# Two branches in the matmul engine's program with their two paths in the other order

## The chip, the cores and the metric

The kernel runs on one core of one Trainium2 chip. The metric is the device time of one execution in microseconds. Before the change the median of three runs is 691.9 us (691.54 to 692.65). The engines of a core run their own programs beside each other and meet at semaphores: TensorE (PE for its matmuls, PEld for the loads of its weights), VectorE (DVE), ScalarE (ACT), GpSimd (POOL), and SyncE (SP), which only starts DMA transfers. [...]

## The reference, cut to what matters

Two layers of a graph network, a residual and a layer norm, on 1250 nodes of 1024 features and 40000 edges:

```python
def _sage_layer(h, edge_src, edge_dst, deg_inv, W_self, W_neigh, b):
    msg = h[edge_src]
    agg = jax.ops.segment_sum(msg, edge_dst, num_segments=h.shape[0])
    mean = agg * deg_inv[:, None]
    return h @ W_self + mean @ W_neigh + b

deg = segment_sum(ones, edge_dst); deg_inv = 1.0 / maximum(deg, 1.0)
h = relu(_sage_layer(x, src, dst, deg_inv, W_self0, W_neigh0, b0))
out = _sage_layer(h, src, dst, deg_inv, W_self1, W_neigh1, b1)
return _layernorm(x + out)
```

Here `x` is 1250 x 1024 and `src` and `dst` have 40000 entries sorted by `dst`; the weights are 1024 x 1024, everything is float32.

## The kernel before

The sum over edges is done as a product with a dense matrix of counts, A (1250 x 1250, padded to 1280): entry (s, d) is how many edges run from s to d. It is built by PE from one-hot rows in 160 groups of 250 edges (L462), copied by ACT (L675) and added up by POOL (L377). All other products are in float16, with each operand split into a high and a low half, so that three matmuls stand for one float32 product.

PE's program, in order, with the names and lines that matter:

- `node_tiles(..., 0)` (L535; its matmuls are L517): x times W_neigh0, in ten tiles of 128 nodes, with the counting matmuls between. Its loop is L526.
- `self_part` (L537, matmuls L544): W_self0 times x in eight blocks of features, with the rest of the counting; the loop is L553. One block is left over and comes last (L567).
- the first branch, L607: `neighbours(with_rest)` (L585). It sums the degrees (30 matmuls, L595), and then for each of 8 blocks of features and 3 chunks of nodes multiplies by A (`neighbour_part`, L569; 20 matmuls of L581 for each). Blocks 1 to 7 are a loop (L602). DVE divides each result by the degree and adds the self part (L1110, L1117).
- `node_tiles(..., 1)` (L614; again matmuls of L517): h times W_neigh1, a loop (L526).
- the second branch, L663: `tiles(with_rest)` (L656). For each of ten tiles 48 matmuls of h times W_self1 (L629) and 40 of A times the product before (L650). The first two tiles are written out, the other eight are a loop (L659).

Both branches ask for `nwin`, a number that the kernel computes from the edges and that each engine reads from memory. It is 1 where every group of edges touches a window of 24 neighbouring destinations and no count is too big for float16 (the common path, `with_rest=False`), and 53 else (the general path, `with_rest=True`), where A has a second, low half: the general path has the same matmuls and as many again for that half (L593, L577, L643), fed by transfers. With this case's data the trace has matmuls of L595, L581, L629 and L650 and none of L593, L577 and L643, so `nwin` is 1.

An If with an Else is built as a compare-and-branch ahead of the first body, which goes to the second body where the condition doesn't hold, and an unconditional branch at the end of the first body, over the second. Both bodies stand in the program in full. A loop ends with a compare-and-branch back to its start.

What follows the branches: after L607's paths PE waits for `pre_ready` (L612) and `h_tail_zero` (L613), then the first panel waits at L512 for h's low half and at L513 for each of the eight pieces of W_neigh1's low half, which DVE makes (L245). After L663's paths nothing follows: PE drains (L70 of a library file) and meets the other engines at the end of the block.

Of the kernel before, what the change touches and what calls it, by code (L numbers as in the profile page):

```python
# [24 lines left out]
def gnn_kernel(nc, x, src, dst, Wn0, Ws0, b0, Wn1, Ws1, b1, out):  # L25
# [44 lines left out]
    with ExitStack() as ctx:  # L70
# [162 lines left out]
        def load_weights(eng, name):  # L233
            _, buf, dram = WN[name]
            d = dram.rearrange("(k p) d -> p k d", p=P)
            for k in range(0, KT, 2):
                landed = wn0_in[k // 2] if name == "wn0" else w_in[name]
                eng.dma_start(raw(buf, k, 2), d[:, k:k + 2, :]).then_inc(landed, 16)
# [21 lines left out]
        def slice_in(eng, turn, j):  # L260

            eng.wait_ge(rest_in[j % 2], 16 * (turn * (JT // 2) + j // 2 + 1))
            return slices[:, j % 2]
# [85 lines left out]
        def _(pool):  # L349
# [29 lines left out]
            def adds(i):  # L379

                _, bases = nc.values_load_multi_w_load_instructions(
                    base_i[0:1, bass.ds(LOT * i, LOT)], engines=[pool.engine], min_val=0,
                    max_val=(NPAD - WIN) // 2, skip_runtime_bounds_check_because="clamped where it is computed")
                for r in range(LOT):
                    add(LOT * i + r, r % RING, isinstance(i, int) and i == 0 and r == 0, bases[r])
# [56 lines left out]
        def _(pe):  # L442
# [91 lines left out]
            nwin = pe.value_load(nwin_i[0:1, 0:1], min_val=1, max_val=NWIN)  # L534
# [34 lines left out]
            def neighbour_part(f, n, with_rest):  # L569
                if not isinstance(f, int):  # L570
                    pe.wait_ge(pre_ready, 3 * f + n - 2)
                for j in range(JT):
                    z = [zflat[0:TP, bass.ds((2 * f + 2 + a) * BLK + j * P, P)] for a in range(2)]
                    if with_rest:
                        r = slice_in(pe, UNITS + 3 * f + n, j)
                        for a in range(2):
                            ins = pe.matmul(ps[:, n, 0:CH[n]], z[a], r[:, 0:CH[n]], start=(j == 0 and a == 0),  # L577
                                            stop=False)
                        ins.then_inc(rest_used, 1)
                    for a in range(2):  # L580
                        ins = pe.matmul(ps[:, n, 0:CH[n]], z[a], AF[0:TP, j, CO[n]:CO[n] + CH[n]],  # L581
                                        start=(j == 0 and a == 0 and not with_rest), stop=(j == JT - 1 and a == 1))
                ins.then_inc(unit_ready, 1)

            def neighbours(with_rest):  # L585

                for n in range(3):
                    if DEG[n] < 3:
                        pe.wait_ge(self_kept, 3 * KEPT)
                    for j in range(JT):  # L590
                        if with_rest:
                            r = slice_in(pe, n, j)
                            pe.matmul(ps[:, DEG[n], 0:CD[n]], ones16[0:TP, :], r[:, 0:CD[n]], start=(j == 0),  # L593
                                      stop=False).then_inc(rest_used, 1)
                        ins = pe.matmul(ps[:, DEG[n], 0:CD[n]], ones16[0:TP, :], AF[0:TP, j, CO[n]:CO[n] + CD[n]],  # L595
                                        start=(j == 0 and not with_rest), stop=(j == JT - 1))
                    ins.then_inc(deg_ready, 1)
                neighbour_part(0, 0, with_rest)
                neighbour_part(0, 1, with_rest)
                pe.wait_ge(deg_read, 3)  # L600
                neighbour_part(0, 2, with_rest)
                with pe.Fori(1, KT) as f:  # L602
                    for n in range(3):
                        neighbour_part(f, n, with_rest)

            pe.wait_ge(A_ready, 1)
            with pe.If(nwin > 1):  # L607
                neighbours(True)
            with pe.Else():
                neighbours(False)  # L610

            pe.wait_ge(pre_ready, 3 * KT - 1)  # L612
            pe.wait_ge(h_tail_zero, 1)  # L613
# [42 lines left out]
            def tiles(with_rest):  # L656
                tile(0, 0, True, with_rest)
                tile(0, 1, True, with_rest)
                with pe.Fori(1, IT) as i:  # L659
                    for r in range(2):  # L660
                        tile(i, r, False, with_rest)

            with pe.If(nwin > 1):  # L663
                tiles(True)
            with pe.Else():
                tiles(False)

        @block.scalar
        def _(act):
# [569 lines left out]
```

## Time and profile before

| What | us |
| --- | --- |
| median of three runs | 691.9 |
| the profiled execution, own time | 688.98 |
| its span, first to last instruction | 687.3 |
| PE busy | 647.4 (94%) |
| DVE busy | 384.5 (56%) |
| ACT busy | 198.1 (29%) |
| POOL busy | 118.6 (17%) |

One execution was profiled; it took 688.98 us, of which 687.3 us lie between the first and the last instruction. Busy times are shares of that span. Matmuls are pipelined: one takes 339 to 379 ns from its start to its end, and the next starts before it has ended. So the idle time that the profile shows between two matmuls is counted from the end of the first, not from where the next would have started.

### The profile page before, as it was taken

To read this page: it belongs to the slowest core of one execution; us is meant where nothing else is said; L and a number is where in the kernel's file an instruction comes from. 1 tells how busy PE (TensorE), PEld (TensorE's weight loads), DVE (VectorE), ACT (ScalarE), POOL (GpSimd) and SP (SyncE) were. 2 spreads that over 40 slices of the span, in tenths; PEclk is the share of its full clock that TensorE was granted. 3 is DMA by queue.
4 is the path that set the end of the run, shared out by engine and by line. 5 is a ranking of instruction groups with operands and counts; after the bars stand their busy time and mean duration, and the time that the engine had idled before them with its cause. 6 is when DMAs were issued, how large, how long until landed. Compare 5 with 4: busy or idle time off the path is not lost.

```text
span 687.3 us, 11585 instructions
## 1 busy us (share of the span) xinstructions
PE 647.4 (94%) x3400; PEld 334.8 (49%) x3400; DVE 384.5 (56%) x1001; ACT 198.1 (29%) x349; POOL 118.6 (17%) x196
## 2 busy tenths in 40 slices
PE   3589989997999999999999999999899999999995
PEld 3544545543566666555555444444344444444442
DVE  7687487869977776268789855341033222323223
ACT  5472824344343444113336401231100000000000
POOL 4001336632333333100000000000041111001100
PEclk9699999999999999999999999999999999999998
DMA  8606000000000000060000510000311111110100
GB/s 320 242 1 244 2 0 0 0 1 0 1 1 2 0 0 0 3 246 1 0 0 0 195 50 1 0 0 0 94 46 47 62 61 61 61 60 32 54 31 23
DMA packets 11394, 33.42 MB, mean 49 GB/s; under 512 B 1976, under 2 KB 2136, under 8 KB 11360
## 3 DMA queue, kind: packets, MB, share of 16 engines
q1 hardware_dynamic: 11360, 32.99, 13.2%
q8 instruction: 18, 0.29, 0.2%
q14 instruction: 16, 0.13, 0.1%
HBM read 27.87 MB, written 5.12 MB: 48 GB/s over the span
## 4 chain that ended last, share of the span: by engine, by line
PE 87%; issue 4%; DVE 3%; ACT 1%; POOL 0%; POOLq 0%; DVEq 0%; ACTq 0%
PE ps L517 26%; PE ps L629 15%; PE ps L544 15%; PE ps L650 13%; PE ps L581 12%; PE ps L462 4%; PE ps L595 1%; DVE scratch L907 1%; DVE lohot L905 1%; DVE xz L940 1%; PE ps L489 1%; POOL A L377 0%; DVE ws L245 0%; PE ps L474 0%; ACT scratch L675 0%
## 5 line engine op out<-in xcount | busy, mean ns | idle before, releaser
L517 PE MATMUL ps<-wn,xz 128*128 128x512 f16 x480 | 118.0, 385 | 3.4 <-DVE wn L245 3.4
L544 PE MATMUL ps<-xz,ws 128*128 128x420 f16 (+1 forms) x576 | 114.8, 339 | 0.0
L629 PE MATMUL ps<-wn,zh 128*128 128x512 f16 x480 | 105.4, 379 | 2.1 <-issue 2.1
L907 DVE TENSOR_SCALAR scratch<-iota_q,table 125x240 f16<-125x240 f16 x320 | 104.8, 327 | 0.1
L517 PE MATMUL ps<-ws,zh 128*128 128x512 f16 x480 | 103.8, 379 | 0.0
L905 DVE TENSOR_SCALAR lohot<-iota_lo,table 125x128 f16<-125x128 f16 x320 | 88.3, 276 | 20.9 <-PE ps L462 20.2
L377 POOL TENSOR_TENSOR A<-A,scratch 128x120 int32 x160 | 72.2, 451 | 135.7 <-ACT scratch L675 104.1
L675 ACT ACTIVATE scratch<-ps 128x240 uint16<-128x240 f32 x160 | 58.6, 370 | 111.1 <-PE ps L462 88.8
L650 PE MATMUL ps<-xz,A 128*128 128x512 f16 x400 | 88.0, 379 | 0.0
L581 PE MATMUL ps<-A,zh 128*128 128x420 f16 (+1 forms) x480 | 84.7, 340 | 0.0
L629 PEld LDWEIGHTS ps<-wn,zh 128*128 (+1 forms) x480 | 46.8, 98 | 59.3 <-issue 3.1
L517 PEld LDWEIGHTS ps<-ws,zh 128*128 (+1 forms) x480 | 47.0, 98 | 56.5
L544 PEld LDWEIGHTS ps<-xz,ws 128*128 (+1 forms) x576 | 55.7, 97 | 34.3 <-ACT scratch L675 0.3
L517 PEld LDWEIGHTS ps<-wn,xz 128*128 (+1 forms) x480 | 47.1, 98 | 45.9 <-issue 6.1
L462 PE MATMUL ps<-scratch,lohot 125*128 125x240 f16 x320 | 58.9, 267 | 8.6 <-ACT scratch L675 6.5
L581 PEld LDWEIGHTS ps<-A,zh 128*128 (+1 forms) x480 | 46.9, 98 | 37.6
L650 PEld LDWEIGHTS ps<-xz,A 128*128 (+1 forms) x400 | 39.2, 98 | 47.2
L436 POOL TENSOR_TENSOR ws<-ws 128x1024 f32<-128x1024 f32 x10 | 23.5, 2350 | 194.3 <-DMA ws<-in_x 116.9
L1184 DVE SCALAR_TENSOR_TENSOR ws<-ps,S,ws 128x1024 f32<-128x1024 f32 x10 | 12.8, 1284 | 74.4 <-PE ps L629 62.0
L813 ACT ACTIVATE ln<-ln 128x1 f32<-128x1 f32 x10 | 2.0, 203 | 179.0 <-DVE ln L1200 179.0
L462 PEld LDWEIGHTS ps<-scratch,lohot 125*128 125x128 f16 x320 | 30.8, 99 | 41.0 <-DVE scratch L907 6.1
L1190 DVE SCALAR_TENSOR_TENSOR ws<-ps,dinvT,ws 128x512 f32<-128x512 f32 x20 | 15.0, 751 | 55.4 <-PE ps L650 55.4
(122 smaller groups left out, 432.4 us busy)
## 6 DMA issues: line engine op xcount, KB each, us to landing
ws<-in_L_gnn_W_neigh SPq DMA_DIRECT2D x8, 1024.0 KB, 12.8
zh<-in_x SPq DMA_DIRECT2D x9, 512.0 KB, 8.5
ws<-in_x SPq DMA_DIRECT2D x9, 512.0 KB, 3.2
out<-ws SPq DMA_DIRECT2D x18, 256.0 KB, 2.2
ws<-in_L_gnn_W_self SPq DMA_DIRECT2D x4, 1024.0 KB, 8.8
wn<-in_L_gnn_W_self SPq DMA_DIRECT2D x4, 1024.0 KB, 8.1
ws<-in_L_gnn_b SPq DMA_DIRECT2D x1, 512.0 KB, 4.7
zh<-in_x SPq DMA_DIRECT2D x1, 392.0 KB
```

Source lines behind the costliest of these rows:

```text
L377: pool.tensor_tensor(a, a, stage32[0:TP, r], ALU.add).then_inc(counts_added, 1)
L436: pool.tensor_tensor(xres[r], xres[r], b1bc, ALU.add).then_inc(xb_ready, 1)
L462: ins = pe.matmul(ps[0:TP, 8 - banks + r, 0:HN], lohot[0:EP, slot, k, :], qhot[0:EP, slot, k, :], start=(k == 0), stop=(k == CK - 1))
L517: ins = pe.matmul(ps[0:TP, 2 * r + half, :], lhs(a, k, t), w[:, k, b, half * HD:(half + 1) * HD], start=(k == 0 and a == 0 and b == 0), st ...
L544: ins = pe.matmul(ps[:, b, 0:CH[n]], ws[:, k, a, bass.ds(f * P, P)], xT[h][:, k, CO[n]:CO[n] + CH[n]], start=(k == 0 and a == 0 and h == 0 ...
L581: ins = pe.matmul(ps[:, n, 0:CH[n]], z[a], AF[0:TP, j, CO[n]:CO[n] + CH[n]], start=(j == 0 and a == 0 and not with_rest), stop=(j == JT - ...
L629: ins = pe.matmul(ps[0:TP, g + half, :], zh[:, k, a, bass.ds(t * TP, TP)], wn[:, k, b, half * HD:(half + 1) * HD], start=(k == 0 and a == ...
L650: ins = pe.matmul(ps[0:TP, g + 2 + half, :], AF[0:TP, j, bass.ds(t * TP, TP)], z1[b][:, j, half * HD:(half + 1) * HD], start=(j == 0 and b ...
L675: act.activation(stage[0:TP, r], ps[0:TP, 8 - banks + r % banks, 0:HN].rearrange("p (j w) -> p j w", j=JT), ACT.Copy).then_inc(counts_copi ...
L905: dve.tensor_scalar(lohot[0:EP, r, k, :], iota_lo[0:EP, :], lo[0:EP, b, bass.ds(row, 1)], None, ALU.is_equal)
L907: ins = dve.tensor_scalar(qhot[0:EP, r, k, :], iota_q[0:EP, :], q[0:EP, b, bass.ds(row, 1)], None, ALU.is_equal)
L1190: dve.scalar_tensor_tensor(yh, ps[0:TP, g + 2 + h, :], dinvT[0:TP, bass.ds(t, 1)], yh, ALU.mult, ALU.add).then_inc(y_ready, 1)
```

## The change

The condition of both branches is turned round, and with it the order of the two bodies: the common path stands right behind the compare-and-branch, and the general path stands behind Else. The loops, the matmuls, the waits and the data are the same, and no other engine's program differs. The whole diff:

```diff
@@ -604,10 +604,10 @@
                         neighbour_part(f, n, with_rest)
 
             pe.wait_ge(A_ready, 1)
-            with pe.If(nwin > 1):
+            with pe.If(nwin < 2):
+                neighbours(False)
+            with pe.Else():
                 neighbours(True)
-            with pe.Else():
-                neighbours(False)
 
             pe.wait_ge(pre_ready, 3 * KT - 1)
             pe.wait_ge(h_tail_zero, 1)
@@ -660,10 +660,10 @@
                     for r in range(2):
                         tile(i, r, False, with_rest)
 
-            with pe.If(nwin > 1):
+            with pe.If(nwin < 2):
+                tiles(False)
+            with pe.Else():
                 tiles(True)
-            with pe.Else():
-                tiles(False)
 
         @block.scalar
         def _(act):
```

In the program as built, PE's rows at three places change. (`ps` are the accumulators, `xz`, `zh`, `ws`, `wn` and `A` operands in on-chip memory, `lohot` the low half of A that only the general path uses, and a number at a row's end how often it stands there in a row.) First the entry at L607, before:

```order
L544 MATMUL ps<-xz,ws 128x420 x48
L544 MATMUL ps<-xz,ws 128x410 x24
L607 COMPARE_AND_BRANCH
L593 MATMUL ps<-lohot,ones 128x420
L595 MATMUL ps<-A,ones 128x420
```

and now:

```order
L544 MATMUL ps<-xz,ws 128x410 x24
L607 COMPARE_AND_BRANCH
L595 MATMUL ps<-A,ones 128x420 x20
L595 MATMUL ps<-A,ones 128x440 x10
L581 MATMUL ps<-A,zh 128x420 x40
L581 MATMUL ps<-A,zh 128x410 x20
L602 UNCONDITIONAL_BRANCH
```

What stood behind the branch were matmuls of the general path, and the branch went over all of them; now it is the common path. Second the exit of the common path at the end of the loop L602, before:

```order
L581 MATMUL ps<-A,zh 128x410 x20
L602 REGISTER_ALU
L602 COMPARE_AND_BRANCH
L609 UNCONDITIONAL_BRANCH
L517 MATMUL ps<-ws,zh 128x512 x96
L526 UNCONDITIONAL_BRANCH
```

and now:

```order
L581 MATMUL ps<-A,zh 128x410 x20
L602 REGISTER_ALU
L602 COMPARE_AND_BRANCH
L607 UNCONDITIONAL_BRANCH
L593 MATMUL ps<-lohot,ones 128x420
L595 MATMUL ps<-A,ones 128x420
```

Before, the panels of L517 stood right behind the loop; now the general path lies between, and an unconditional branch goes over it. Third the entry at L663, before:

```order
L526 COMPARE_AND_BRANCH
L663 COMPARE_AND_BRANCH
L629 MATMUL ps<-wn,zh 128x512 x48
L643 MATMUL ps<-xz,lohot 128x512 x40
L650 MATMUL ps<-xz,A 128x512 x40
```

and now:

```order
L526 COMPARE_AND_BRANCH
L663 COMPARE_AND_BRANCH
L629 MATMUL ps<-wn,zh 128x512 x48
L650 MATMUL ps<-xz,A 128x512 x40
L629 MATMUL ps<-wn,zh 128x512 x48
L650 MATMUL ps<-xz,A 128x512 x40
L659 UNCONDITIONAL_BRANCH
```

Again the common path now follows its branch directly; behind its loop L659 an unconditional branch now goes over the general path to the end of PE's program.

## Rows read from the trace of the kernel before

**Rows 1.** The page: busy time, code transfers, chain of waits, costliest groups.

```profile
PE 647.4 (94%) x3400; PEld 334.8 (49%) x3400; DVE 384.5 (56%) x1001; ACT 198.1 (29%) x349; POOL 118.6 (17%) x196
...
q8 instruction: 18, 0.29, 0.2%
...
PE 87%; issue 4%; DVE 3%; ACT 1%; POOL 0%; POOLq 0%; DVEq 0%; ACTq 0%
...
L544 PE MATMUL ps<-xz,ws 128*128 128x420 f16 (+1 forms) x576 | 114.8, 339 | 0.0
...
L517 PE MATMUL ps<-ws,zh 128*128 128x512 f16 x480 | 103.8, 379 | 0.0
```

**Rows 2.** Chain of waits, 478 to 500 us: start us, us, what.

```profile
477.89 9.71 PE ps L517 x45
487.60 0.04 issue
487.64 0.82 PE ps L629 x3
488.46 2.09 issue
490.56 9.45 PE ps L629 x43
```

**Rows 3.** Chain of waits, 289 to 300 us.

```profile
288.90 4.87 PE ps L544 x28
293.77 0.12 issue
293.89 5.58 PE ps L595 x30
```

**Rows 4.** PE's sequencer by line: ns min/median/max, first and last start us.

```profile
L607 PEldq COMPARE_BRANCH  x1: 3325/3325/3325, 290.5 to 290.5; - x1
...
L663 PEldq COMPARE_BRANCH  x1: 3774/3774/3774, 483.8 to 483.8; - x1
...
L602 PEldq COMPARE_BRANCH  x7: 83/215/235, 317.4 to 380.8; - x7
...
L526 PEldq COMPARE_BRANCH  x7: 83/215/254, 88.4 to 483.7; - x7
...
L659 PEldq COMPARE_BRANCH  x4: 83/215/222, 562.1 to 676.1; - x4
...
L553 PEldq COMPARE_BRANCH  x3: 83/215/242, 217.3 to 278.1; - x3
...
L559 PEldq COMPARE_BRANCH  x1: 208/208/208, 278.2 to 278.2; - x1
```

**Rows 5.** DMA queue q8 in 290:293, 484:487, 488:489.5, 301:409: packets, MB, share.

```profile
q8 instruction: 1, 0.02, 2.0%
...
q8 instruction: 1, 0.02, 2.9%
...
q8 instruction: 1, 0.02, 3.9%
...
q8 instruction: 1, 0.02, 0.1%
```

**Rows 6.** Chain of waits, 380 to 392 us.

```profile
379.83 4.18 PE ps L581 x24
384.00 8.20 PE ps L517 x38
```

**Rows 7.** PE's sequencer at the waits L512 and L513.

```profile
L512 PEldq EVENT_SEMAPHORE  x1: 51/51/51, 381.0 to 381.0; - x1
...
L513 PEldq EVENT_SEMAPHORE  x8: 51/51/51, 381.1 to 392.6; - x8
```

**Rows 8.** Timeline of DVE, 370 to 394 us: start us, us, what.

```profile
374.22 0.59 DVE L1117 TENSOR_TENSOR scratch<-scratch,wn 128x410 f32<-128x410 f32 x1 [0.16 <-DVE scratch L1110]
...
381.32 0.60 DVE L1117 TENSOR_TENSOR scratch<-scratch,wn 128x420 f32<-128x420 f32 x1
...
391.28 1.28 DVE L245 SCALAR_TENSOR_TENSOR ws<-ws,S 128x1024 f16<-128x1024 f32 x1 [1.22 <-ACT ws L702]
```

**Rows 9.** Busy time by stretch: PE, PEld, DVE, ACT, POOL, then clock, DMA.

```profile
488.00:491.00 3.00, 0.91 (x6) 0.21 (x3) 1.28 (x1) 2.04 (x2) 0.00 (x0) 1.00 0.79 182
...
680.00:687.30 7.30, 0.01 (x1) 0.00 (x0) 2.67 (x7) 1.02 (x2) 0.00 (x0) 0.72 0.17 55
```

**Rows 10.** PE's sequencer at the end of the block (L70).

```profile
L70 PEldq DRAIN  x1: 3837/3837/3837, 676.2 to 676.2; - x1
...
L70 PEldq EVENT_SEMAPHORE  x1: 51/51/51, 687.3 to 687.3; - x1
```

## The prediction

> **What bounds the kernel now.** I read the page first. PE is busy for 647.4 of 687.3 us and holds 87% of the chain of waits; "issue", time in which an engine waited for nothing that the profile shows, holds 4% [rows 1]. So what counts is where PE itself stands still. The chain around the two branches of the diff comes next. At L663 it goes from the last matmuls of L517 to three of L629, then 2.09 us of "issue", then the rest of L629 [rows 2]. At L607 there are 0.12 us of "issue" between L544 and L595 [rows 3]. No engine is named in either, so I asked for the records of PE's own sequencer. There the two branches stand out: L607 took 3325 ns and L663 3774 ns, while the four loops' branches took 83 to 254 ns, the jumps back included, and L559, which jumps over a short body, 208 ns [rows 4]. Last the DMA queues: q8 carries "instruction" packets, 18 in the span, 0.29 MB, so 16 KB each [rows 1]; one falls into each of the two slow branches, and one into the 2.09 us stall [rows 5]. I read this as follows: the two long jumps go to code that isn't there yet, and PE's sequencer stands until it has been fetched.
>
> How long is such a fetch? The share of 16 DMA engines gives the packet's time: 2.0% of 3 us x 16 is 0.96 us at L607, 2.9% of 3 us x 16 is 1.39 us at L663, 3.9% of 1.5 us x 16 is 0.94 us in the stall [rows 5]. The two branches differ by 0.45 us, their packets by 0.43 us. So a jump to absent code takes about 2.37 us plus its packet.
>
> Most of that costs nothing, since the sequencer runs ahead of the matmuls. It reached L607 at 290.5, and L544 kept PE at work until 293.77: 3.27 us of cover against 3.33. It reached L663 at 483.8, with L517 until 487.60: 3.8 us against 3.77 [rows 2 to 4].
>
> **The change part by part.** 1. Both branches now fall through. Such a compare-and-branch takes 83 ns, the shortest of each loop's (the one that leaves it) [rows 4], beside 3 us of queued matmuls. What goes is idle time and the overlap that is lost with it: matmuls of L544 follow each other every 4.87/28 = 0.174 us and last 0.339, so 0.16 us more than shown; for L517 9.71/45 = 0.216 against 0.379, again 0.16 [rows 1 to 3]. At L607 that is 0.12 + 0.16 = 0.28 us, at L663 0.04 + 0.16 = 0.20 us. What is late next there: nothing. PE's other wait there, for A, is not what held it, since the 0.12 us follow the end of a branch that took 3.3 us; behind L663 no wait stands ahead of L629.
>
> 2. The stall after three matmuls of L629 goes too: 2.09 + 0.16 = 2.25 us [rows 2]. The target of the jump lay near the end of its 16 KB piece, and the next piece was asked for only once the jump had landed. When PE comes to a piece in order, it has been fetched: the loops L526, L602 and L659 and the straight code between them show no other "issue" in these stretches [rows 2, 3, 6]. Sum of 1 and 2: 0.28 + 0.20 + 2.25 = 2.73 us, all on the chain.
>
> 3. The exit of the common path is new: an unconditional branch at the end of loop L602, over the general path, to the panels of L517. It is a long jump forward like the two that go, so I price it like them. The loop's last compare-and-branch starts at 380.8 and takes 83 ns [rows 4], so the jump starts at 380.9. L581 keeps PE at work until 384.00 [rows 6]: cover 3.1 us. The last group's wait doesn't shorten the cover: it is for the sum at 374.22 + 0.59, long before; and L612's wait is met at 381.32 + 0.60, inside the jump [rows 8]. Two of three packets took 0.95 us, one 1.39; I take a jump of 3.4 us, near the two. Then the waits L512 and L513 at 51 ns, 0.1 us apart [rows 7], now stand behind the jump and no longer under cover: 380.9 + 3.4 + 0.2 = 384.5 for the first matmul of L517, 0.5 us idle and 0.16 of overlap, about 0.7 us. Bounds: zero, if it hides fully, and 1.1 with the slower of the two jumps; with a second stall behind it, as at L663, 0.7 + 2.25 = 2.95. I keep that stall out of the likeliest case, since of the two jumps in the trace one has it and one not, and here 96 matmuls of written-out code follow. A PE that starts the panels late meets no new wait: the last of W_neigh1's pieces (391.28 + 1.28) comes just before its matmuls now, and this can only get easier.
>
> [...]
>
> 4. Behind loop L659 a jump to the end of the program is new as well. PE's sequencer now drains from 676.2 and meets the others at 687.3 [rows 10]; PE has nothing to do after 680 while DVE, ACT and the stores finish the last tile [rows 9]. A jump of 3.4 us, even with a second fetch of 3 us, ends by 683. Cost zero; 7 us of cover.
>
> 5. The loops move in the code, their bodies don't change. No other engine's program changes, and none waits for PE's program but for its matmuls. [...]
>
> Sum: 2.73 - 0.7 = 2.0 us less. Against the profiled execution: 688.98 - 2.0 = 687.0 us (span 687.3 to 685.3). The timed median is 691.9, 2.9 above the profiled one, which I take as a constant: 689.9 us.
>
> **The rivals.** A (nothing gained): the long jumps only change places, and the exit brings a second stall like that at L663. Gain 2.73 - 2.95 = -0.2: 692.1 us, within 0.2%. For it: just one of the two jumps was free of it. Against: the stall came with only three matmuls behind the jump; written-out code on the other side makes it a matter of place. [...]
>
> B (no such thing as slow code): the 2.09 us stay, being something else, and the change trades short branches. Gain 0.48 - 0.7: 692.1 us. For it: "issue" names no cause, and ACT works beside it for 2.04 of 3 us [rows 9]. Against: the 3774 ns and the packet inside the stall. [...]
>
> C (slower): at the exit the cover is gone. If the sequencer came to the jump with no matmuls queued, because it is held ahead of the last group of L581 by the wait for L1117's sum, PE would stand for the whole jump, 3.77, the waits' 0.2, the overlap's 0.16 and the second stall's 2.25: 6.4 us against 2.73. Time 695.6. It decides from a loss of 2.73 + 1.4 = 4.1 us at the exit. Against: that sum was there 5.5 us before the loop's last branch [rows 4, 8].
>
> That the change doesn't do what it says I exclude: the rows of the program show the bodies exchanged, and this data takes the common path.
>
> **How the numbers follow.** The forecast 80%, A 9%, B 4%, C 7%. A measurement of this kernel can tell about 0.2%, 1.4 us, from no change. The forecast's own range is 1.6 (exit at 1.1) to 2.7 us of gain (exit free), 689.2 to 690.3; with 0.3 us of scatter below and 0.7 above, where the three runs before lie up to 0.75 over their median, 688.9 to 691.0. A, B and C stay outside, 20%. Faster by over 0.2%: 78%, the forecast less a little for scatter. Within: A, B and that little, 15%. Slower: C, 7%.
>
> **What would show it.** Right: L607 and L663 as compare-and-branches of 83 ns; no "issue" before L595 and none in the first 48 matmuls of L629; an unconditional branch at the end of L602 of some 3.4 us and 0.3 to 0.9 us of idle PE ahead of the first L517; PE's drain still long before the block's end. Wrong: a stall of 2 us some matmuls behind the exit (A), the 2.09 us still there (B), several us idle at the exit (C), or code packets inside the loops, where now one falls into 108 us [rows 5].

## The result and the profile after

The changed kernel takes 688.67 us (median of 6, 687.47 to 690.29), the kernel before 691.94 in the same set (6, 691.07 to 692.76): a ratio of 0.9954, interval 0.9937 to 0.9971. That is 3.3 us less, where 2.0 were forecast, and 0.2 us below the range. A later set makes it smaller: 0.9965 (0.9942 to 0.9988). Over these two sets and a third one of the kernel before, the 18 executions of the changed kernel have a mean of 688.9, the 76 of the kernel before one of 691.4: 2.5 us less, with two standard errors of 0.8 (2.4 us less in the two sets that hold both).

Single executions of one kernel lie far apart: these 76 of the kernel before go from 687.4 to 695.6, with a standard deviation of 1.9 us. The profiled execution after took 690.29 us (span 688.6), more than the profiled one of before, 688.98. So the two traces can't be compared by their ends; they have to be compared by stretches.

First the two branches, as PE's sequencer recorded them after the change (ns min/median/max, first and last start; it has two records on each line now, the compare-and-branch ahead of the first body and the unconditional one behind it). PEldq is the profile's label for what this text calls PE's sequencer. Under it the traces list PE's branches, its waits (EVENT_SEMAPHORE) and its drain [rows 4, 7, 10], and these records run ahead of the matmuls: before the change the last branch of L602 stands there at 380.8, while PE worked on L581 until 384.00 [rows 4, 6].

```profile
L607 PEldq COMPARE_BRANCH  x2: 80/1830/3581, 293.6 to 383.8; - x2
...
L663 PEldq COMPARE_BRANCH  x2: 77/1912/3748, 487.6 to 677.5; - x2
```

The branches themselves now take 80 and 77 ns where they took 3325 and 3774 [rows 4]. The long jumps are the ones behind the bodies: 3581 ns at 383.8, at the exit of the loop L602, and 3748 ns at 677.5, behind the last loop. The chain of waits of the profile after (start us, us, what) at L607:

```profile
285.94 10.90 PE ps L544 x62
296.85 5.22 PE ps L595 x29
```

and at L663:

```profile
477.99 13.38 PE ps L517 x62
491.37 8.63 PE ps L629 x40
```

Against [rows 3] the 0.12 us of "issue" are gone, and against [rows 2] the 2.09 us after three matmuls of L629 and the 0.04 ahead of them: PE goes through both places without a stop. At the exit, where PE went through before [rows 6], it now stops. PE's timeline there:

```profile
382.81 3.98 PE L581 MATMUL ps<-A,zh 128*128 128x420 f16 x22
387.61 2.75 PE L517 MATMUL ps<-ws,zh 128*128 128x512 f16 x12 [0.82 <-DVE ws L245]
```

The profile names DVE's L245 as what ended these 0.82 us. It wasn't: the chain has that instruction from 385.71 to 386.91, 0.7 us before PE went on. The jump, which started at 383.8 and took 3.58 us, ended at 387.4, and only then came the wait that stands behind it:

```profile
385.71 1.20 DVE ws L245
386.91 0.70 issue
387.61 6.42 PE ps L517 x29
```

```profile
L512 PEldq EVENT_SEMAPHORE  x1: 51/51/51, 387.4 to 387.4; - x1
```

A releaser that had long been done is a sign to look for another one, here the engine's own sequencer. The last jump costs nothing: PE drains at 681.3 in 72 ns and meets the others at 688.6, with 7 us to spare as before [rows 10].

```profile
L70 PEldq DRAIN  x1: 72/72/72, 681.3 to 681.3; - x1
...
L70 PEldq EVENT_SEMAPHORE  x1: 51/51/51, 688.6 to 688.6; - x1
```

The code packets, 16 KB each, are 17 instead of 18 [rows 1]:

```profile
q8 instruction: 17, 0.28, 0.2%
```

For the rest of the text the **branch stretch** is the time from the start of the last matmul of L544 to the end of the last of L650, read from the single records. It holds both branches and all PE work between and behind them. It is 386.6 us in the first trace of before and 384.8 us in that of after: 1.8 less. The part ahead of it, which the change doesn't touch, was 3.1 us longer in the trace after (293.4 and 296.5 us), which is why the profiled execution after was the longer one.

### The profile page after: what moved, and what is told of

Same layout as the page of the kernel before. It is cut to its first block, busy times and chain, and to the rows that moved or that the text cites. A ratio compares the mean times of both kernels' runs of the same rounds, so it can differ in the third digit from the quotient of the medians.

```text
span 688.6 us, 11587 instructions
## 1 busy us (share of the span) xinstructions
PE 648.6 (94%) x3400; PEld 335.0 (49%) x3400; DVE 384.8 (56%) x1001; ACT 198.2 (29%) x349; POOL 118.9 (17%) x196
## 4 chain that ended last, share of the span: by engine, by line
PE 87%; issue 4%; DVE 3%; ACT 1%; POOL 0%; POOLq 0%; DVEq 0%; ACTq 0%
PE ps L517 27%; PE ps L629 15%; PE ps L544 15%; PE ps L650 13%; PE ps L581 12%; PE ps L462 4%; PE ps L595 1%; DVE scratch L907 1%; DVE lohot L905 1%; DVE xz L940 1%; PE ps L489 1%; DVE ws L245 1%; POOL A L377 0%; PE ps L474 0%; ACT scratch L675 0%
## 5 line engine op out<-in xcount | busy, mean ns | idle before, releaser
L517 PE MATMUL ps<-wn,xz 128*128 128x512 f16 x480 | 120.0, 389 | 3.4 <-DVE wn L245 3.4
L544 PE MATMUL ps<-xz,ws 128*128 128x420 f16 (+1 forms) x576 | 114.8, 339 | 0.0
L629 PE MATMUL ps<-wn,zh 128*128 128x512 f16 x480 | 105.2, 379 | 0.0
L517 PE MATMUL ps<-ws,zh 128*128 128x512 f16 x480 | 103.8, 379 | 0.8 <-DVE ws L245 0.8
L650 PE MATMUL ps<-xz,A 128*128 128x512 f16 x400 | 88.0, 379 | 0.0
L581 PE MATMUL ps<-A,zh 128*128 128x420 f16 (+1 forms) x480 | 84.7, 340 | 0.0
L517 PEld LDWEIGHTS ps<-ws,zh 128*128 (+1 forms) x480 | 46.9, 98 | 57.6 <-issue 1.2
L629 PEld LDWEIGHTS ps<-wn,zh 128*128 (+1 forms) x480 | 47.0, 98 | 56.6
L544 PEld LDWEIGHTS ps<-xz,ws 128*128 (+1 forms) x576 | 55.7, 97 | 34.3 <-ACT scratch L675 0.3
L517 PEld LDWEIGHTS ps<-wn,xz 128*128 (+1 forms) x480 | 47.4, 99 | 47.3 <-issue 8.4
L581 PEld LDWEIGHTS ps<-A,zh 128*128 (+1 forms) x480 | 46.9, 98 | 37.6
L650 PEld LDWEIGHTS ps<-xz,A 128*128 (+1 forms) x400 | 39.1, 98 | 47.2
```

Of the source, the lines that this page charges most:

```text
L517: ins = pe.matmul(ps[0:TP, 2 * r + half, :], lhs(a, k, t), w[:, k, b, half * HD:(half + 1) * HD], start=(k == 0 and a == 0 and b == 0), st ...
L544: ins = pe.matmul(ps[:, b, 0:CH[n]], ws[:, k, a, bass.ds(f * P, P)], xT[h][:, k, CO[n]:CO[n] + CH[n]], start=(k == 0 and a == 0 and h == 0 ...
L629: ins = pe.matmul(ps[0:TP, g + half, :], zh[:, k, a, bass.ds(t * TP, TP)], wn[:, k, b, half * HD:(half + 1) * HD], start=(k == 0 and a == ...
L650: ins = pe.matmul(ps[0:TP, g + 2 + half, :], AF[0:TP, j, bass.ds(t * TP, TP)], z1[b][:, j, half * HD:(half + 1) * HD], start=(j == 0 and b ...
```

## The experiments

Theory 1: the two long jumps go to code that has to be fetched first; what PE loses is the jump beyond its queued matmuls, and a second fetch where the target lies close to the end of a 16 KB piece. Its rivals: B, the stall at L629 is something else; theory 2, the timed executions lose more at the same stalls; theory 3, the gain beyond 2.0 us is scatter of the part ahead; and, from the fourth run on, theory 4: idle PE lowers the clock behind it.

**The same two kernels again.** No edit.

> The kernel before, unchanged, profiled once more. Theory 1 (jumps to absent code, sized as in the first trace): the same stalls at the same places, 0.1 us of idle PE ahead of L595, some 2.1 us after three matmuls of L629, branches of 3.3 to 3.8 us at L607 and L663; ratio 1.00. Theory 2 (the timed executions lose more at the jumps than the profiled one did, which would explain 3.3 us gained where 2.0 were forecast): here these stalls together are over 3.5 us instead of 2.3. Theory 3 (the rest of the gain is scatter of the part ahead of the branches): that part, from the start to the first matmul of the last self block, differs from the first trace by a microsecond or more, and the part behind does not.

> The changed kernel, profiled once more. Theory 1: from the last matmul of L544 to the last of L650 it takes 1.8 us less than before, give or take 0.3, as between the first two traces; the jump at the end of L602's loop 3.3 to 3.8 us, 0.6 to 1.1 us of it seen by PE; ratio about 0.997. Theory 3: the ratio of the timed runs lies between 0.995 and 0.998 and moves from set to set with the part ahead of the branches.

Measured: before against itself 0.9996 (0.9971 to 1.0021), after 0.9965 (0.9942 to 0.9988). The branch stretch is 386.7 and 384.9 us, 1.8 apart again. The chain of the second trace of before has the stall at the same place:

```profile
489.05 0.65 PE ps L629 x3
489.69 1.89 issue
491.58 9.89 PE ps L629 x45
```

The jumps at L607 and L663 took 3.82 and 3.33 us in it, and the one at the exit 3.68 us in the second trace of after. The part ahead of the stretch took 294.4 and 293.2 us, so it was 3.3 us shorter than in the first trace of after: theory 3 holds for that trace.

**One branch at a time.** Of the two hunks of the diff one stays and the other is left out:

```diff
             pe.wait_ge(A_ready, 1)
-            with pe.If(nwin > 1):
-                neighbours(True)
-            with pe.Else():
-                neighbours(False)
+            with pe.If(nwin < 2):
+                neighbours(False)
+            with pe.Else():
+                neighbours(True)
```

and likewise for `tiles` alone.

> Only the second branch (L663) turned round. Theory 1: the 2.25 us stall and the 0.2 us ahead of it go, the first branch keeps its 0.28 us and no jump comes new on the path but one at the program's end, which the last tile hides: 2.45 us less than before, so 0.5 to 0.7 us less than with both turned; ratio 0.9965. Rival B (the stall is not a code fetch): no gain.

> Only the first branch (L607) turned round. Theory 1: 0.28 us gained at the entry, 0.7 to 1.1 us lost at the exit, and the 2.45 us at L663 as before: 0.4 to 0.8 us slower than before, ratio 1.001. Rival (the entry at L607 is what the change gains by): faster by over 1 us.

Measured: L663 alone 0.9957 (0.9932 to 0.9983), L607 alone 1.0006 (0.9980 to 1.0032). So all of the gain is at L663. On the traces the first hunk costs a little; that it makes the kernel slower by itself the times alone don't show. L663 alone has a branch stretch of 384.4 us, 0.4 to 0.5 less than the changed kernel, near what was expected. L607 alone was expected at 387.0 to 387.4 and has 388.7. Its chain has the stall, and the matmuls behind it are slow:

```profile
488.98 0.82 PE ps L629 x3
489.80 2.15 issue
491.96 8.12 PE ps L629 x29
```

29 matmuls in 8.12 us is 0.28 us each, where the same matmuls take 0.22 elsewhere (9.45 us for 43) [rows 2]. Busy time by stretch (PE, PEld, DVE, ACT, POOL, then the granted clock, DMA share and GB/s) says why:

```profile
484.00:489.80 5.80, 5.80 (x27) 2.27 (x24) 0.00 (x0) 0.79 (x1) 0.00 (x0) 1.00 0.02 6
489.80:492.00 2.20, 0.04 (x2) 0.05 (x2) 1.28 (x1) 1.61 (x2) 0.00 (x0) 1.00 0.75 220
492.60:496.00 3.40, 3.40 (x10) 1.18 (x9) 0.00 (x0) 0.00 (x0) 0.00 (x0) 0.51 0.70 276
```

PE is fully busy, then idle for 2.2 us, and shortly after it has work again the granted clock is at half (0.51) for some 3.4 us. By the starts of the matmuls that costs 1.7 us on top of the stall. The row of [rows 9] can't rule that out for the first trace of before, since it ends at 491.0, 0.4 us behind that stall; but the stretch behind it has 1.00 as well:

```profile
491.00:500.00 9.00, 9.00 (x43) 4.12 (x42) 0.00 (x0) 0.00 (x0) 0.00 (x0) 1.00 0.31 118
```

This is theory 4's start.

**The stall taken away and moved, without touching what runs.** Dead matmuls at the head of a general path shift all code behind them and are never executed. In the kernel before, 48 in `tiles`:

```diff
             def tiles(with_rest):
+                if with_rest:
+                    for _ in range(48):
+                        pe.matmul(ps[0:TP, 7, :], zh[:, 0, 0, 0:TP], wn[:, 0, 0, 0:HD], start=True, stop=True)
                 tile(0, 0, True, with_rest)
```

or 29 of the same kind in `neighbours`; and in the changed kernel 121 in `neighbours`.

> The kernel before, with 48 more matmuls at the head of the general path behind L663, which this data never takes; so all code that runs is the same, and the target of the jump at L663 lies 96 instructions further on, no longer near the end of a 16 KB piece. Theory 1: the jump at L663 still takes 3.3 to 3.8 us and a packet, but the 2.1 us of idle PE after three matmuls of L629 are gone; from the last matmul of L544 to the last of L650 2.25 us less than before; mean of the timed runs 2.3 us less, ratio 0.9967. Rival B (the stall is no code fetch): it stays, ratio 1.00.

> The kernel before, with 29 more matmuls at the head of the general path behind L607, never taken: the target of the jump at L607 now lies 7 instructions ahead of the end of a piece, and the target at L663 is moved away from one. Theory 1: the stall moves: PE stands for 2.2 to 2.6 us after three matmuls of L595, and no longer at L629; the sum stays within 0.4 us of before, ratio 1.00. Rival B: the stall stays at L629, none at L595.

> The changed kernel, with 121 more matmuls at the head of the general path behind L607, never taken: the jump at the end of the common path lands 10 instructions ahead of the end of a piece. Theory 1 (and what the rival A of the prediction asked for): the exit's 0.9 us of idle PE are followed by a second stall of some 2 us after one or two matmuls of L517, so 1.8 to 2.4 us slower than the changed kernel and about as fast as before. Rival (the place in a piece doesn't matter): as the changed kernel.

With 48 in `tiles` the jump at L663 (L666 in that file) is as long as ever and the stall is gone:

```profile
L666 PEldq COMPARE_BRANCH  x1: 3634/3634/3634, 486.2 to 486.2; - x1
```

```profile
483.93 6.04 PE ps L517 x28
489.98 10.43 PE ps L629 x48
500.41 1.73 PE ps L650 x8
```

Ratio 0.9960 (0.9939 to 0.9980), branch stretch 384.4 us: adding 96 instructions that never run (each matmul comes with a load of weights, 3400 of each on the page [rows 1]) gains as much as turning L663. With 29 in `neighbours` of before, the stall is at L595 (L598 there), and the chain at L629 (L632) has none:

```profile
295.25 0.66 issue
295.91 0.71 PE ps L598 x3
296.61 4.32 issue
300.93 5.09 PE ps L598 x16
```

It is twice as long as expected, and the branch stretch is 391.2 us where 386.6 was expected. The timed ratio is 1.0017 (0.9994 to 1.0040); the profiled execution, 695.11 us, was the slowest of its twelve, so this trace is no typical one. Two rows tell of both surprises:

```profile
296.60:300.90 4.30, 0.01 (x1) 0.00 (x0) 0.00 (x0) 0.00 (x0) 0.00 (x0) 0.71 0.95 366
300.90:305.00 4.10, 4.07 (x12) 1.75 (x12) 0.66 (x1) 0.00 (x0) 0.00 (x0) 0.50 1.03 418
```

At this place SP has just started 4 MB of W_neigh1, so the second code packet stands among bulk transfers that fill the DMA engines (a share of 0.95 in the stall, against 0.75 in the one at L629 of the run above). The packet itself took 0.96 us, no longer than others; it started late, 2.62 us behind the end of the jump, against 0.74 to 1.01 us behind the jumps at L663 in the six traces of the kernel before. That the bulk transfers make it late fits, but it was not tested by itself. And the clock is at half from inside the stall on; by the starts of the matmuls that costs 2.1 us here. With 121 in the changed kernel the exit gets its second stall, the prediction's rival A made to order:

```profile
387.20 1.02 PE ps L517 x4
388.23 2.04 issue
390.26 9.85 PE ps L517 x37
```

```profile
391.50:395.00 3.50, 3.50 (x11) 1.23 (x9) 2.21 (x5) 1.15 (x1) 0.86 (x1) 0.51 0.92 355
```

Again half clock follows. The branch stretch is 389.0 us, 4.1 over the changed kernel: 2.2 for the stall, 1.7 for the clock, the rest a longer jump. The timed ratio is 0.9977 (0.9960 to 0.9995); 1.8 to 2.4 us over the changed kernel were expected, and from this ratio and that of the changed kernel it is about 0.8, with intervals that overlap. The profiled execution, 693.75 us, was the slowest of its 13 (the others 688.94 to 691.64), so the 4.1 us are those of a slow one; the size of the loss is not settled by the times.

All three kernels were laid out by counting PE's instructions on from the stall of the first trace. How many of them a piece holds was the author's assumption, and no row shows it. In the first no end of a piece is near the target by that count, and no stall came. The count left 7 instructions in the second and 10 in the third, and the records between the jump and the stall have just these: four weight loads and three matmuls; two waits, four weight loads and four matmuls (the expectation's "one or two matmuls" read its own 10 wrongly). So at both places the stall came where the count had put it.

The records of q8 show the rest of the mechanism. The 14 traces of this text hold 27 branches of PE that took 3.28 to 3.88 us. Each has one code packet inside it, and each has one more that starts 0.72 to 2.62 us behind its end. So a second piece was asked for behind each of these 27 jumps, also where PE didn't stop. Together with the three placed kernels this says that PE stopped where what was left of the first piece ran out before the second had come.

**One branch instead of two.** The common path in one piece, panels included:

```diff
+            def layers(with_rest):
+                neighbours(with_rest)
+                pe.wait_ge(pre_ready, 3 * KT - 1)
+                pe.wait_ge(h_tail_zero, 1)
+                node_tiles(lambda a, k, t: zh[:, k, a, bass.ds(t * TP, TP)], ws, 1)
+                pe.wait_ge(w_low, 4 * KT)
+                tiles(with_rest)
+
             pe.wait_ge(A_ready, 1)
+            with pe.If(nwin < 2):
+                layers(False)
+            with pe.Else():
+                layers(True)
```

(the two branches and what stood between them go).

> One branch instead of two: the common path of both, with the panels between, stands in one body, and the general path with panels of its own behind Else. The common path has no long jump but the one at the program's end. Theory 1: no idle PE at L595, at the first L517 behind the loop or at L629: from the last matmul of L544 to the last of L650 2.7 us less than before, 0.9 less than the changed kernel; mean of the timed runs 2.7 us below before, ratio 0.996. Rival (a program that is 430 instructions longer costs elsewhere): no faster than the changed kernel.

Measured: 687.83 us (median of 12), 0.9939 (0.9916 to 0.9961). The chain runs from L544 to the last tile with no "issue" at all (L617 and L638 are L629 and L650 in that file):

```profile
283.92 11.08 PE ps L544 x63
295.01 5.41 PE ps L595 x30
300.41 84.53 PE ps L581 x480
384.95 103.60 PE ps L517 x480
488.55 10.36 PE ps L617 x48
```

Its branch stretch is 383.8 us, 1.0 less than the changed kernel's, as expected. It has the lowest time of all; the timed ratios of the two, 0.9939 and 0.9965, have intervals that overlap, so that it beats the changed kernel is shown by the stretches (one trace against two) and not by the times.

**How often the clock falls.** The kernel before, four more profiles.

> The kernel before, one more profile (the first of four of the same kernel). The question is whether the stall at L629 costs more than its 2.25 us. Theory 4 (idle PE makes the granted clock fall to half at times, as behind the stalls of the runs with only L607 turned, with the moved stall and with the stall at the exit): in one to three of the four profiles the clock is at 0.5 for some us shortly behind the stall, and L629 to L650 then take 1.7 us more; so the stall's mean price is 2.25 us and a part of 1.7. Theory 1 alone: full clock there in all four.

> As the first of the four: clock at 0.5 behind the stall in one to three of them by theory 4, in none by theory 1 alone. By both, the time from the last matmul of L544 to the last of L650 is 386.6 us without such a stretch and 388.3 with one.

> As the first of the four. By theory 3 (scatter ahead of the branches) the start of the last self block moves by up to 3 us between the four, with the loads of x and the stretches of half clock in the first 170 us.

> As the first of the four: 386.6 us from the last matmul of L544 to the last of L650 with full clock behind the stall, 388.3 us with a stretch of half clock there (theory 4 alone).

| trace of the kernel before | ahead of the stretch, us | idle in L629, us | half clock behind it | branch stretch, us |
| --- | --- | --- | --- | --- |
| first | 293.4 | 2.09 | no | 386.6 |
| second | 294.4 | 1.89 | no | 386.7 |
| third | 296.1 | 2.48 | yes | 388.6 |
| fourth | 295.6 | 2.50 | no | 387.0 |
| fifth | 297.0 | 2.37 | yes | 388.5 |
| sixth | 294.9 | 1.85 | no | 386.2 |
| mean | 295.2 | 2.20 | 2 of 6 | 387.3 |

The third trace, ahead of the stall, in it and behind it, and the sixth behind it:

```profile
485.00:491.10 6.10, 6.08 (x28) 2.39 (x26) 0.00 (x0) 0.80 (x1) 0.00 (x0) 1.00 0.01 3
491.10:493.50 2.40, 0.01 (x1) 0.00 (x0) 1.28 (x1) 1.60 (x2) 0.00 (x0) 1.00 0.91 241
494.20:497.40 3.20, 3.20 (x9) 1.11 (x8) 0.00 (x0) 0.00 (x0) 0.00 (x0) 0.50 0.62 250
```

```profile
494.20:497.40 3.20, 3.20 (x16) 1.47 (x15) 0.00 (x0) 0.00 (x0) 0.00 (x0) 1.00 0.24 95
```

Nine matmuls in 3.2 us against sixteen. Theory 4 holds: in two of four traces, and in two of six in all, the stall is followed by half clock. In the five traces without a stall of this size (both of the changed kernel, L663 alone, 48 in `tiles`, one branch) the granted clock is 1.00 from 180 us to the end of the last tile. The two branch stretches with it have a mean of 388.6 us, the four without it 386.6: 2.0 longer, of which 1.7 is the slower clock and some 0.3 the longer stall (2.43 against a mean of 2.08). The fourth trace had as long a stall and full clock, so the length of the stall alone doesn't decide; what does stays open. Theory 3 holds too: the part ahead of the branches moves by 3.6 us between six traces of one kernel.

## Why the prediction was right and wrong

The direction, the two places, and the mechanism came out as predicted; the time, 688.67 us, lies 0.2 us under the range of 688.9 to 691.0. Two things failed: the clock behind the stall, for which the sum has no term, and the step from one trace to the timed runs. By its steps, with the mean of six traces of before and two of after (a loss is counted from start to start of the matmuls):

| term | forecast, us | measured, us |
| --- | --- | --- |
| entry at L607 | 0.28 gained | 0.44 (0.28 to 0.78) |
| entry at L663 | 0.20 gained | 0.06 (0 to 0.20) |
| stall in L629 | 2.25 gained | 2.36 (2.02 to 2.66) |
| clock behind the stall | no term | 0.56 gained (1.7 in 2 of 6) |
| exit of L602 | 0.7 lost | 1.03 lost (0.99 and 1.08) |
| sum | 2.0 less | 2.4 less |

- Steps 1 and 2, the fall-through and the stall, are right; the 0.20 us at L663 are there in only two of six traces. The dead code showed that the stall is a matter of where the target lies: rival B is out. Against the 3.28 to 3.88 us of the long jumps, the 14 traces have 76 to 88 ns where such a branch isn't taken, and 207 to 258 where it is taken back to the start of a loop or over a short body.
- Step 3, the exit, is right in kind and a little small: the two jumps there took 3.58 and 3.68 us, where I had taken 3.4. Its bound of 1.1 held. No second stall came behind it, and the run that moved the target next to the end of a piece got one: rival A was a matter of place, as weighed. How near: with 121 dead matmuls, 242 instructions, put in, the stall came 10 instructions behind the target; so in the changed kernel the exit's target has 252 instructions ahead of that end.
- Step 4, the jump at the program's end, is right: 3.7 us, hidden.
- Step 5 has the bodies right, but the sum has no term for the clock. For that there was one trace, and there a row with 1.00 that ends 0.4 us behind the stall [rows 9]. In a third of the traces of before the stall is followed by half clock, and so taking it away gains some 0.6 us more on average, as far as six traces tell. The exit cost 0.3 us more than its term, so part of this cancels: with all terms as measured the forecast would have been 691.9 - 2.4 = 689.5 us, still inside the range.
- So what put the time outside the range is the last step: "2.9 above the profiled one, which I take as a constant", and the 0.3 us of scatter below. The 2.9 us were chance: in the changed kernel the median of the first set lies 1.6 us below its profiled execution, that of the second 2.4 above. Single executions of before scatter with a standard deviation of 1.9 us; the three runs that I had, 691.5 to 692.7, happened to lie close together. From that deviation I work out a standard error of about 0.8 us for the mean of six executions (1.9 divided by the root of six), and somewhat more for a median; the first set's 3.3 us, against 2.5 over all sets, is within about one such error. That the 0.8 us between 689.5 and 688.67 are anything but scatter the runs don't show.
- Rival C, no cover at the exit, is out: the sequencer reached the jump at 383.8, 3 us before its matmuls ended.

## What to carry to other kernels

Look at the records of an engine's own sequencer where the chain says "issue" and names nobody: a branch that took over 3 us where others took 0.2 had, all 27 times in these traces, a code packet inside it. Put the path that runs directly behind its branch, but count the jump that comes new at its end: at L607 that cost 1.0 us for 0.4 gained, and all of the net gain came from L663, whose path ends the program. Join branches that ask the same question, so that the jump over the other path comes where the engine has nothing left to do. Where the forecast is under a per cent, get the scatter of single executions before giving a range: three runs that agree don't show it.

## What the runs showed of the hardware

- A short idle time of PE can cost more than itself: behind stalls of 1.9 to 4.3 us the granted clock was at half for some us in five of nine traces that have such a stall (two of six of before, L607 alone, the moved stall, the stall at the exit). That cost 1.7 us more in four of them and 2.1 us in the moved stall.
- The same code fetch stalls PE by 1.9 to 2.5 us from trace to trace, and the second packet goes with it: in the six traces of before the three stalls of 1.9 to 2.1 us have packets of 0.92 to 0.99 us; of the three of 2.4 to 2.5 us two have packets of 1.4 us, and one has a packet that began 0.25 us later than the others. At another place, where 4 MB of weights had just been sent for, the stall was 4.3 us.
- In the part ahead of the branches the clock differs between executions too. In the first 180 us of the first traces, of before and of after, at 90 to 100 us:

```profile
90.00:100.00 10.00, 7.45 (x40) 3.61 (x38) 7.74 (x33) 3.66 (x9) 4.14 (x10) 1.00 0.00 1
```

```profile
90.00:100.00 10.00, 7.34 (x32) 3.23 (x30) 7.10 (x31) 2.92 (x7) 3.27 (x8) 0.85 0.00 1
```

The code is the same there; this and a later start of the first products (42.2 and 43.2 us) are part of the 3.1 us by which the profiled execution after was behind when it came to the first branch.
